# A routed FFN's row norm moved from VectorE to ScalarE in a two-layer block kernel

## The edit

The sum in `hm` signals ScalarE. ScalarE squares the rows with an accumulating pass (`hmA`, into the free `tT`), takes the root with the 1/512 and the epsilon folded in (`hmR`) and, after VectorE's reciprocal (`hmB`), scales the rows (`hmN`). VectorE's `hmA` is gone. The lists of all engines are drawn anew; of these only the lines around `hm` of block 5 and around `head/7` are shown.

```diff
 ORDER, "ACT":
-        bc2/6 z/6 exp1.0/6 a0/5 a1/5 exp1.1/6 dR/4 bc3/6 dN/4 exp2.0/6 d0/4 bc4/6 exp2.1/6 exp3.0/6 d1/4 conv2/7 hmR/5 Lt0/4
+        bc3/6 d0/4 exp2.0/6 d1/4 hmA/5 hmR/5 exp2.1/6 hmN/5 bc4/6 h0/5 Lt0/4 exp3.0/6 Lh0/4 Lt1/4 u/7 exp3.1/6 Lt2/4 bc5/6
...
 ORDER, "DVE":
-        xa1/4 dA/4 S1.0/6 gate/6 dB/4 at0/5 S1.1/6 score/5 at1/5 S2.0/6 d0/4 hm1/5 d1/4 hmA/5 S2.1/6 Lv0/4 hmB/5 conv2/7
+        S1.0/6 d0/4 hm1/5 d1/4 S1.1/6 S2.0/6 hmB/5 gate/6 S2.1/6 Lv0/4 h0/5 S3.0/6 Lv1/4 Lv2/4 S3.1/6 Lv3/4 h1/5 S4.0/6
...
-        S15.1/7 Fv7/6 head/7 Fv8/6 Fv9/6 y0/7 y1/7 hA/7 Fv10/6 hB/7 ffend/6 cA/6 cB/6 at0/7 at1/7 score/7 hm1/7 hmA/7 xa0/6
+        S12.1/7 Fv8/6 S13.0/7 S13.1/7 Fv9/6 S14.0/7 Fv10/6 S14.1/7 S15.0/7 S15.1/7 ffend/6 cA/6 head/7 cB/6 y0/7 y1/7 hA/7
...
+        tT_rows = tT[:, :, :].rearrange("p c n -> p (c n)").rearrange("p (t n) -> p t n", t=NT)
...
 ScalarE:
+                    elif kind == "hmA":
+                        act.wait_ge(hm_summed, s + 1)
+                        for t in range(NT):
+                            last = nc.scalar.activation(tT_rows[:, t, :], a[:, t, :], ACT.Square,
+                                                        accum_out=ln["hm"].va[:, t:t + 1])
+                        last.then_inc(hm_squared, 1)
                     elif kind == "hmR":
-                        root("hm", s, NT)
+                        act.wait_ge(hm_squared, s + 1)
+                        nc.scalar.activation(ln["hm"].sd[:, 0:NT], ln["hm"].va[:, 0:NT], ACT.Sqrt, scale=1.0 / DM,
+                                             bias=eps_rms[:, 0:1]).then_inc(sd_ready["hm"], 1)
+                    elif kind == "hmN":
+                        act.wait_ge(norm_ready["hm"], s + 1)
+                        for t in range(NT):
+                            last = nc.scalar.activation(a[:, t, :], a[:, t, :], ACT.Copy, scale=ln["hm"].rs[:, t:t + 1])
+                        last.then_inc(hs_ready, 1)
...
 VectorE:
-                        step(nc.vector.tensor_tensor(a[:, :, :], a[:, :, :], dbuf, ALU.add))
-                    elif kind == "hmA":
-                        va, mv = ln["hm"].va, ln["hm"].mv
-                        settle()
-                        moments("hm", a)
-                        step(nc.vector.tensor_tensor(va[:, 0:NT], mv[:, 0:NT, 0], mv[:, 0:NT, 0], ALU.mult))
-                        settle()
-                        step(nc.vector.tensor_tensor(va[:, 0:NT], va[:, 0:NT], mv[:, 0:NT, 1], ALU.add))
-                        settle()
-                        nc.vector.tensor_scalar(va[:, 0:NT], va[:, 0:NT], EPS_RMS, None, ALU.add)\
-                            .then_inc(var_ready["hm"], 1)
+                        nc.vector.tensor_tensor(a[:, :, :], a[:, :, :], dbuf, ALU.add).then_inc(hm_summed, 1)
                     elif kind == "hmB":
-                        inverse_root("hm", s, NT)
-                        for t in range(NT):
-                            ins = nc.vector.tensor_scalar(a[:, t, :], a[:, t, :], ln["hm"].rs[:, t:t + 1], None, ALU.mult)
-                            if t < NT - 1:
-                                step(ins)
-                        ins.then_inc(hs_ready, 1)
+                        dve.wait_ge(sd_ready["hm"], s + 1)
+                        nc.vector.reciprocal(ln["hm"].rs[:, 0:NT], ln["hm"].sd[:, 0:NT]).then_inc(norm_ready["hm"], 1)
```

More of the change, by code:

```diff
@@ new lines @@
+        xp0/0 xp1/0 xp2/0 xp3/0 xp0/1 xp1/1 xp2/1 bdt/0 dl0/0 bc0/0 bc1/0 dl1/0 xp3/1 bc2/0 bc3/0 bc4/0 bdt/1 ws0/0 wvo0/0
+        bc5/0 bc6/0 wvo1/0 ws1/0 wvo2/0 bc7/0 wvo3/0 bc8/0 wvo4/0 dl0/1 bc9/0 dl1/1 bc10/0 bc11/0 bc12/0 bc13/0 tmean/0
+        bc14/0 bc15/0 bc0/1 bc1/1 y0/0 y1/0 q/1 bc2/1 k/1 e0/1 e1/1 a0/0 a1/0 at0/0 bc3/1 score/0 at1/0 t0/1 t1/1 e2/1 e3/1
+        bc4/1 t2/1 h0/0 h1/0 t3/1 Fg0/0 bc5/1 Fu0/0 bc6/1 Fg1/0 bc7/1 Fu1/0 Fg2/0 Fu2/0 xp0/2 Fd0/0 xp1/2 Fd1/0 Fg3/0 Fu3/0
+        Fg4/0 Fu4/0 Fd2/0 Fg5/0 Fd3/0 Fu5/0 Fg6/0 Fu6/0 Fg7/0 Fu7/0 Fd4/0 Fd5/0 Fg8/0 bc8/1 Fu8/0 Fd6/0 Fg9/0 Fu9/0 Fg10/0
@@ new lines @@
+        Fu10/0 Fd7/0 Fd8/0 bc9/1 bc10/1 xp2/2 Fd9/0 Fd10/0 bc11/1 xp3/2 bc12/1 c0/0 bc13/1 c1/0 bc14/1 xa0/0 bc15/1 xa1/0
+        bdt/2 xp0/3 y0/1 y1/1 dl0/2 d0/0 d1/0 bc0/2 Lg0/0 Lu0/0 Lg1/0 bc1/2 Lu1/0 a0/1 a1/1 bc2/2 Lg2/0 Lu2/0 at0/1 at1/1
+        score/1 Lg3/0 Ld0/0 Lu3/0 Lg4/0 dl1/2 Ld1/0 Lu4/0 Lg5/0 Lu5/0 Ld2/0 h0/1 h1/1 Ld3/0 xp1/3 Lg6/0 Lu6/0 Lg7/0 xp2/3
+        Ld4/0 Ld5/0 Lu7/0 Lg8/0 Lu8/0 Ld6/0 Lg9/0 Lu9/0 Lg10/0 xp3/3 Ld7/0 Lu10/0 Fg0/1 Fu0/1 Fg1/1 Ld8/0 Fu1/1 bc3/2 Ld9/0
+        Ld10/0 Fg2/1 Fu2/1 Fg3/1 Fd0/1 Fd1/1 Fu3/1 Fd2/1 Fg4/1 Fu4/1 Fg5/1 Fd3/1 Fu5/1 bc4/2 Fg6/1 Fd4/1 Fu6/1 bc5/2 Fg7/1
@@ new lines @@
+        bc6/2 Fu7/1 Fd5/1 Fg8/1 bc7/2 Fu8/1 Fg9/1 Fd6/1 Fu9/1 bc8/2 Fg10/1 Fd7/1 Fd8/1 Fu10/1 bdt/3 bc9/2 Fd9/1 bc10/2 dl0/3
+        dl1/3 Fd10/1 bc11/2 bc12/2 c0/1 bc13/2 c1/1 xa0/1 q/3 xa1/1 bc14/2 bc15/2 k/3 bc0/3 d0/1 d1/1 bc1/3 e0/3 Lg0/1 e1/3
+        y0/2 Lu0/1 Lg1/1 Lu1/1 y1/2 t0/3 e2/3 Lg2/1 bc2/3 Lu2/1 Lg3/1 Lu3/1 Lg4/1 t1/3 a0/2 e3/3 a1/2 Lu4/1 Ld0/1 Ld1/1
+        Lg5/1 Lu5/1 Ld2/1 at0/2 score/2 at1/2 t2/3 Ld3/1 Lg6/1 Lu6/1 t3/3 Lg7/1 bc3/3 Lu7/1 bc4/3 Ld4/1 Ld5/1 Lg8/1 Lu8/1
+        Lg9/1 Lu9/1 h0/2 Ld6/1 h1/2 bc5/3 Lg10/1 Ld7/1 Lu10/1 Fg0/2 Ld8/1 Fu0/2 Ld9/1 Ld10/1 bc6/3 xp0/4 Fg1/2 Fu1/2 Fg2/2
@@ new lines @@
+        Fu2/2 bc7/3 Fg3/2 Fd0/2 Fd1/2 Fu3/2 bc8/3 Fg4/2 xp1/4 Fu4/2 Fg5/2 Fd2/2 Fu5/2 bc9/3 Fd3/2 Fg6/2 Fd4/2 Fu6/2 Fd5/2
+        bc10/3 Fg7/2 Fu7/2 bc11/3 Fg8/2 Fd6/2 Fu8/2 xp2/4 Fd7/2 Fg9/2 Fd8/2 Fu9/2 Fg10/2 bc12/3 Fu10/2 Fd9/2 xp3/4 bc13/3
+        bc14/3 Fd10/2 bc15/3 c0/2 bdt/4 c1/2 xa0/2 xa1/2 bc0/4 y0/3 bc1/4 dl0/4 y1/3 bc2/4 xp0/5 dl1/4 d0/2 xp1/5 d1/2 Lg0/2
+        Lu0/2 a0/3 Lg1/2 a1/3 Lu1/2 at0/3 score/3 at1/3 Lg2/2 Ld0/2 Lu2/2 bc3/4 Lg3/2 Lu3/2 bc4/4 Ld1/2 Lg4/2 Lu4/2 Ld2/2
+        Lg5/2 xp2/5 Lu5/2 Ld3/2 Lg6/2 Lu6/2 Ld4/2 Lg7/2 Lu7/2 h0/3 Lg8/2 h1/3 Lu8/2 Ld5/2 Ld6/2 Lg9/2 bc5/4 Lu9/2 bc6/4
@@ new lines @@
+        Ld2/3 Lg5/3 xp2/6 Lu5/3 Lg6/3 Ld3/3 Lu6/3 Ld4/3 Lg7/3 Ld5/3 Lu7/3 Lg8/3 bc7/5 Lu8/3 Ld6/3 bc8/5 Lg9/3 bc9/5 Lu9/3
+        Lg10/3 Ld7/3 Lu10/3 xp3/6 Fg0/4 bc10/5 Fu0/4 Ld8/3 Ld9/3 Fg1/4 Ld10/3 Fu1/4 bc11/5 Fd0/4 Fg2/4 Fu2/4 Fg3/4 Fu3/4
+        bc12/5 bdt/6 Fd1/4 Fd2/4 Fg4/4 Fu4/4 Fg5/4 Fu5/4 Fg6/4 Fu6/4 bc13/5 Fd3/4 bc14/5 Fg7/4 dl0/6 Fu7/4 Fd4/4 bc15/5
+        Fg8/4 Fd5/4 Fd6/4 Fu8/4 Fg9/4 Fu9/4 Fg10/4 bc0/6 Fd7/4 dl1/6 Fd8/4 bc1/6 Fu10/4 Fd9/4 bc2/6 xp0/7 Fd10/4 xp1/7 y0/5
+        c0/4 y1/5 c1/4 xp2/7 xa0/4 xa1/4 a0/5 a1/5 xp3/7 at0/5 at1/5 score/5 bc3/6 d0/4 d1/4 Lg0/4 bc4/6 Lu0/4 Lg1/4 h0/5
@@ new lines @@
+        Lu1/4 Lg2/4 Lu2/4 bc5/6 h1/5 Lg3/4 Lu3/4 Ld0/4 Lg4/4 Ld1/4 Ld2/4 Lu4/4 Lg5/4 Lu5/4 bc6/6 Ld3/4 Lg6/4 Ld4/4 Lu6/4
+        Lg7/4 Lu7/4 bc7/6 Lg8/4 Lu8/4 bc8/6 Ld5/4 Lg9/4 Ld6/4 Lu9/4 Ld7/4 Lg10/4 Lu10/4 Ld8/4 Fg0/5 Ld9/4 Fu0/5 bc9/6 bc10/6
+        Fg1/5 Ld10/4 Fu1/5 Fg2/5 Fd0/5 bc11/6 Fu2/5 Fg3/5 Fu3/5 Fd1/5 Fg4/5 bc12/6 Fu4/5 Fg5/5 Fd2/5 Fu5/5 Fg6/5 bc13/6
+        Fu6/5 bdt/7 Fd3/5 bc14/6 Fd4/5 Fg7/5 Fu7/5 Fd5/5 Fg8/5 bc15/6 Fu8/5 Fg9/5 Fd6/5 Fu9/5 bc0/7 dl0/7 Fd7/5 Fg10/5
+        Fu10/5 Fd8/5 bc1/7 dl1/7 Fd9/5 Fd10/5 bc2/7 y0/6 y1/6 c0/5 c1/5 xa0/5 q/7 xa1/5 a0/6 a1/6 k/7 at0/6 score/6 at1/6
@@ new lines @@
+        e0/7 d0/5 d1/5 e1/7 t0/7 Lg0/5 Lu0/5 e2/7 Lg1/5 h0/6 h1/6 Lu1/5 t1/7 Lg2/5 e3/7 Lu2/5 t2/7 Lg3/5 Ld0/5 Lu3/5 bc3/7
+        bc4/7 Ld1/5 t3/7 Lg4/5 Lu4/5 bc5/7 Lg5/5 Lu5/5 Ld2/5 Lg6/5 Ld3/5 bc6/7 Lu6/5 Lg7/5 Ld4/5 Lu7/5 Lg8/5 Ld5/5 bc7/7
+        Lu8/5 Lg9/5 Lu9/5 Ld6/5 Lg10/5 Lu10/5 Ld7/5 Fg0/6 bc8/7 Fu0/6 Ld8/5 Fg1/6 Fu1/6 Ld9/5 bc9/7 Fg2/6 Ld10/5 Fu2/6 Fg3/6
+        bc10/7 Fd0/6 Fu3/6 Fd1/6 Fg4/6 Fd2/6 Fu4/6 Fg5/6 Fu5/6 bc11/7 Fg6/6 Fu6/6 Fd3/6 bc12/7 bc13/7 Fg7/6 Fd4/6 Fu7/6
+        Fd5/6 bc14/7 Fg8/6 Fd6/6 Fu8/6 Fd7/6 Fg9/6 bc15/7 Fu9/6 Fg10/6 Fu10/6 Fd8/6 Fd9/6 Fd10/6 y0/7 y1/7 c0/6 c1/6 xa0/6
@@ new lines @@
+        Lg5/7 Lu5/7 Lg6/7 Lu6/7 Ld4/7 Lg7/7 Lu7/7 Ld5/7 Lg8/7 Lu8/7 Lg9/7 Lu9/7 Ld6/7 Lg10/7 Lu10/7 Ld7/7 Ld8/7 Ld9/7 Ld10/7""",
+    "ACT": """
+        conv0/0 conv1/0 conv2/0 conv3/0 conv0/1 u/0 conv1/1 acc0/0 bdt/0 conv2/1 dl0/0 bdt2/0 zroot/0 bc0/0 dl1/0 bc1/0 sp/0
+        spw/0 conv3/1 exp0.0/0 exp0.1/0 bc2/0 z/0 exp1.0/0 exp1.1/0 exp2.0/0 bc3/0 u/1 exp2.1/0 exp3.0/0 bdt/1 bc4/0
+        exp3.1/0 exp4.0/0 exp4.1/0 bc5/0 exp5.0/0 abs0/0 abs1/0 wvo0/0 wvo1/0 exp5.1/0 bc6/0 bdt2/1 abs2/0 cvt0/0 abs3/0
+        cvt1/0 exp6.0/0 abs4/0 exp6.1/0 exp7.0/0 wvo2/0 cvt2/0 bc7/0 abs5/0 bc8/0 cvt3/0 abs6/0 cvt4/0 exp7.1/0 abs7/0
+        cvt5/0 dl0/1 abs8/0 cvt6/0 abs9/0 cvt7/0 bc9/0 dl1/1 abs10/0 exp8.0/0 exp8.1/0 abs11/0 sp/1 abs12/0 cvt8/0 abs13/0
+        bc10/0 exp9.0/0 cvt9/0 bc11/0 exp9.1/0 abs14/0 cvt10/0 abs15/0 wvo3/0 exp10.0/0 exp10.1/0 abs16/0 cvt11/0 bc12/0
+        abs17/0 exp11.0/0 abs18/0 cvt12/0 exp11.1/0 wvo4/0 cvt13/0 exp12.0/0 cvt14/0 bc13/0 cvt15/0 cvt16/0 bc14/0 exp12.1/0
+        exp13.0/0 cvt17/0 bc15/0 exp13.1/0 exp14.0/0 cvt18/0 bc0/1 spw/1 exp14.1/0 exp15.0/0 exp15.1/0 bc1/1 q/1 bc2/1
```

(56 more changed lines are left out.)

276 lines of the change are left out of this document (90 added, 186 removed).

## The program it belongs to

```python
x = x + ssm(ctx, z=layernorm(x))        # state-space scan: 16 states, 512 channels
x = x + routed_ffn(layernorm(x))        # below
x = x + attention(layernorm(x), ctx)    # 512 x 512 weights a batch, from ctx alone
x = x + ternary_ffn(layernorm(x))       # hidden width 1365, weights in {-s, 0, s}

def routed_ffn(x):                      # width 512, hidden width 1408
    routed = sigmoid(x @ w_router + b_router) > 0.5
    h = x + (rmsnorm(x, norm1_w) @ wv + bv) @ wo
    h2 = rmsnorm(h, norm2_w)            # h * rsqrt(mean(h * h) + 1e-6) * norm2_w
    mlp = (silu(h2 @ w_gate) * (h2 @ w_up)) @ w_down
    return where(routed, h + mlp, x)
```

## The kernel as it stood

| | |
|---|---|
| time, median of 3 runs | 1360.37 us (1359.25 to 1360.9) |
| the profiled execution: time, span | 1359.54 us, 1357.8 us |
| busy: TensorE, VectorE, ScalarE, GpSimd | 991.5, 1088.1, 792.8, 749.6 us |
| share of the span | 73%, 80%, 58%, 55% |
| mean granted TensorE clock | 0.855 |

### Its profile

How to read it: one execution, slowest core, us unless ns; L and a number is a source line. 1 busy time by engine, 2 the same in 40 slices (tenths; PEclk the granted TensorE clock), 3 DMA queues, 4 the chain that set the end, 5 groups by cost and what they waited for, 6 DMA issues and landing times. The chain is left out here.

```text
span 1357.8 us, 17549 instructions
## 1 busy us (share of the span) xinstructions
PE 991.5 (73%) x5789; PEld 654.1 (48%) x5789; DVE 1088.1 (80%) x1952; ACT 792.8 (58%) x1700; POOL 749.6 (55%) x451
## 2 busy tenths in 40 slices
...
DMA packets 20415, 44.31 MB, mean 33 GB/s; under 512 B 2090, under 2 KB 3626, under 8 KB 20324
## 3 DMA queue, kind: packets, MB, share of 16 engines
...
## 5 line engine op out<-in xcount | busy, mean ns | idle before, releaser
L1272 POOL TENSOR_TENSOR dBu<-du,bcs 128x1024 f32<-128x1024 f32 x128 | 308.3, 2414 | 193.5 <-DVE du L1010 123.8
L1279 POOL TENSOR_TENSOR acc<-acc,dBu 128x1024 f32<-128x1024 f32 x128 | 309.2, 2416 | 165.2 <-DVE dBu L967 159.0
L795 ACT ACTIVATE DA<-delta,negA 128x256 f32<-128x256 f32 x512 | 222.5, 468 | 67.8 <-DVE dBu L967 61.0
L1285 POOL TENSOR_TENSOR arena<-arena 128x256 f16<-128x256 f32 (+1 forms) x176 | 121.1, 690 | 228.7 <-ACT arena L875 228.4
L967 DVE TENSOR_TENSOR dBu<-DA,bcs 128x512 f32<-128x512 f32 x256 | 177.1, 692 | 27.4 <-DVE DA L962 0.9
L962 DVE TENSOR_TENSOR_SCAN DA<-DA,carry,dBu 128x256 f32<-128x256 f32 x256 | 178.2, 741 | 12.9 <-POOL dBu L1272 11.2
L962 DVE TENSOR_TENSOR_SCAN DA<-DA,dBu 128x256 f32<-128x256 f32 x256 | 162.9, 681 | 22.8 <-ACT DA L795 12.6
L1113 DVE SCALAR_TENSOR_TENSOR arena<-arena,GU 128x256 f32<-128x256 f32 (+1 forms) x176 | 72.8, 414 | 71.1 <-ACT arena L869 70.7
L875 ACT ACTIVATE arena<-arena 128x256 f16<-128x256 f32 (+1 forms) x176 | 72.1, 411 | 89.8 <-DVE arena L1117 88.9
L569 PE MATMUL M<-low_rows,sel 96*128 96x256 bf16 x256 | 53.9, 300 | 92.8 <-ACT bcs L803 58.5
L803 ACT ACTIVATE bcs<-M 128x512 f32<-128x512 f32 x128 | 74.8, 586 | 61.5 <-PE M L569 44.6
(11 more groups left out here) (230 smaller groups left out, 2348.9 us busy)
## 6 DMA issues: line engine op xcount, KB each, us to landing
...
```

Source lines behind the costliest of these rows:

```text
L795: last = nc.scalar.activation(dA[j][:, i, :], delta[s % 2][:, e, :], ACT.Exp, scale=negA[:, e * DS + n:e * DS + n + 1])
L1272: nc.gpsimd.tensor_tensor(dBu[k % 3][:, :, :], du[:, :, :], b_row, ALU.mult).then_inc(dbu_ready, 1)
L1279: nc.gpsimd.tensor_tensor(acc[:, :, :], acc[:, :, :], dBu[k % 3][:, :, :], ALU.add)\
L1285: nc.gpsimd.tensor_tensor(pl[c % 3][0:m, :], pb[c % 3][0:m, :], ph[c % 3][0:m, :], ALU.subtract)\
```

## On the chip

Run time went up by 1.6%.

The changed kernel takes 1383.65 us (median of 1377.87 to 1388.78) against 1360.37 us: ratio 1.0163, 95% interval 1.0136 to 1.0189. It is 23 us slower. Its runs spread over 11 us and the trace is of the fastest (1377.87 us, span 1376.0), so the trace holds 18 of the 23 us.

A forecast was written before the change was run, and what follows sets the result against it. The prediction took VectorE to set the pace where blocks overlap. Of at most 21 us off the path it counted 12, and nothing for the new lists: 1360.4 less 12 gives 1348 us, range 1332 to 1366.

The forecast's parts named there:

- What leaves VectorE and what ScalarE gains: Norm of all eight blocks: VectorE loses about 24 us, 3.0 a block; ScalarE gains 28.6 us, 3.6 a block, fitting its gaps.
- What the move is worth on the path: Seven overlapping blocks: at most 21 us come off the path; 12 counted, as VectorE's gaps partly grow when its work shrinks.
- The order, counted as nothing: Newly drawn lists finish block 6's routed FFN ahead of the last block's gate; counted as nothing.
- The end: Behind the last block's gate: a shorter tail, but the scan's last stretch is loaded; counted as nothing.
- The last block's norm: Last block, where TensorE sets the pace: the chain gets one more crossing between engines, worth about +1 us.
- The way to slower: ScalarE's waits delay scans' exponentials some 4 us a block, lists lose VectorE's saving: 1370 us; slower by over 0.2%, chance 0.20.

## Looking back

### Why the prediction was wrong

It forecast 1348 us; the kernel takes 1383.65, 23 us more than before. Two terms of its sum failed: the 12 us that it took off for the norm's move, and the newly drawn order of the work, which it counted as nothing.

The cause of the outcome, as far as the runs show it, is in two parts of about 10 us each: the norm's move loses by itself, and so does the new order of the end. With the norm on ScalarE and the order of before, the kernel takes 0.76% more (0.60 to 0.91%). With the new order up to the gate of block 6 as well (the gate is the product that ends a block's scan) it takes 0.90% more (0.60 to 1.21%), not clearly different from the 0.76%. With the new order to the end, which is the changed kernel, it takes 1.63% more (1.36 to 1.89%). So the second part is the new order of the end. These shares hold in this sequence: with the new order alone, and the norm left on VectorE, the kernel took 1393.94 us, 2.37% more (2.20 to 2.53%), about 32 us, and the norm's move gives about 10 of these back. Either half alone loses, and the losses don't add up.

- **What leaves VectorE and what ScalarE gains.** Forecast 24 and 28.6 us. VectorE's price held: 25.1 (1088.1 to 1063.0). ScalarE's was too high: it gained 20.4 with the move alone (792.8 to 813.2) and 24.5 in the changed kernel (817.3), where four more table loads are in it. A square took 0.62 us and a scaling 0.71, priced at 0.80 each.
- **What the move is worth on the path.** Forecast 12 us saved; this step failed. With the move alone, in the order of before, the kernel got slower, 1371.87 us. VectorE's work fell by 23.1 us and its idle time rose by 36.9. In-order ScalarE waited 20.5 us at squares for VectorE's sum and 11.7 at scalings for VectorE's reciprocal, and in the stretch that was read closely this held up exponentials and tanhs for which VectorE then waited. But before, its root had already waited 21.6 us for VectorE's mean square, so 10.6 are new. That these waits make up the whole loss isn't shown. In the new order the move saves 0.7%, about what was forecast; there ScalarE waits 14.3 us at the norm, 9.6 of it in the last block. So the saving belongs to an order and not to the operation, for which the forecast took it.
- **The order, counted as nothing.** This step failed too. The new order from the gate of block 6 on, alone, costs 0.84% (0.53 to 1.15%); with only that end undone the changed kernel takes 1.0090 of the time before, in place of 1.0163. Ahead of that gate the order costs 20.8 us in the traces where the norm stays on VectorE (1094.5 for 1073.7 us) and none where it is on ScalarE (1081.9 for 1085.1).
- **The end.** The prediction saw that the new lists finish block 6's routed FFN ahead of the last gate and expected a shorter tail, paid for in the scan. The scan paid (block 7 takes 138.3 us for 131.1), but the tail didn't shorten: 155.8 us for 153.0, from the last gate. Before, these chunks filled TensorE's time while the last block went through gate, transposes and norm. Without them, in the trace of the kernel after, TensorE waits 7.2 us for the gate, most of it just ahead of the gate, and 6.8 for block 6's normalised rows for the ternary FFN, which the new lists put behind block 7's sum and square. The end's two orders differ in more than these chunks, and what each difference costs wasn't measured apart.
- **The last block's norm.** Forecast +1 us. From the end of the masked sum (`hm`) to the scaled rows it is 4.5 us for 3.8, +0.7. From the start of that sum to the first matmul of the FFN it is 1256.5 - 1244.7 = 11.8 us for 1237.9 - 1228.7 = 9.2; in that longer stretch TensorE now also transposes block 6's rows first.
- **The way to slower** that it named, ScalarE's waits at the sum and the reciprocal of some 4 us a block with lists that lose VectorE's saving, had both halves in it, but not their sizes. The waits are 4.0 us a block with the move alone and 1.8 in the changed kernel. Its 1370 us are what the move alone takes without any loss by the lists, which is luck.

The Trainium skill ("Perfetto Trace Analysis", Optimizing Scalar/DVE Operations) says that where VectorE is saturated, offloading some of its work to ScalarE may make sense. These runs agree only in the new order: about -10 us there, +10 in the old.
